# Thirteen unread matrix products are taken out of TensorE's waits in a two-block transformer kernel

## The diff under test

The suffixes are taken off the list, and the code that read them goes. The order of all other steps, their banks and their waits stay.

```diff
-pw2_1@5 k3_0@4 h3_0@2 q3_0@1 q3_1@6 h3_1@7 sh2_1@4 pw2_0@2 k3_1@5 ss3_1@1736*4.1 sx2_3@2450 z2@3 ss3_0@6251
-sx2_2@4073*3.4 pw2_3@2 w3@6 sh3_0@0 ss3_3@1457 sx3_1@3260*1.3 pw2_2@4 ss3_2@1253 sx3_0@6740*4.6 ht3_0@5 ab2_0@2
+pw2_1@5 k3_0@4 h3_0@2 q3_0@1 q3_1@6 h3_1@7 sh2_1@4 pw2_0@2 k3_1@5 ss3_1@1736 sx2_3@2450 z2@3 ss3_0@6251
+sx2_2@4073 pw2_3@2 w3@6 sh3_0@0 ss3_3@1457 sx3_1@3260 pw2_2@4 ss3_2@1253 sx3_0@6740 ht3_0@5 ab2_0@2
...
-at3_1@0*1.0 at3_0@7 ut2@3 y3_1@6 y3_0@1
+at3_1@0 at3_0@7 ut2@3 y3_1@6 y3_0@1
...
-    fills_of = {w.partition("@")[0]: [int(n) for n in w.partition("*")[2].split(".")] for w in TENSOR_ORDER if "*" in w}
...
-                if name in fills_of:
-                    count, b = fills_of[name]
-                    before = [use for use in bank_uses[b] if tensor_names.index(use[0]) < tensor_names.index(name)]
-                    wait_for(pe, emptied_by(*before[-1]))
-                    for _ in range(count):
-                        pe.matmul(psum[:, b, 0:P], ident[:, :], ident[:, :], start=True, stop=True)
```

## The program it belongs to

```python
def reference(...):
    x = L0_attn_y                                  # 16 x 256 x 128
    xn = _layernorm(x)
    s = _L0_attn_ref(xn, ...)                      # 16 heads of 64, softmax(q k^T / 8) v, projection
    g = _silu(_L0_ffn_ref(xn, ...))                # relu MLP, width 512
    x = x + s * g
    xn = _layernorm(x)
    s = _L1_attn_ref(xn, ...)                      # binarized weights, 16 heads of 8
    g = _silu(_L1_ffn_ref(xn, ...))                # ternary weights, gelu, layernorm, width 512
    return x + s * g
```

## Baseline

| what | before |
|---|---|
| median of 3 runs | 136.21 us (135.53 to 136.49) |
| the profiled execution's own time | 134.99 us |
| span of its slowest core (core 7) | 133.4 us |
| spans of the eight cores | 131.3 to 133.4 us |
| mean granted TensorE clock of the cores | 0.992 to 1.000 |
| busy: PE, DVE, ACT, POOL (core 7) | 122.3, 109.5, 100.8, 42.5 us |
| the unread products on core 7 (13, as 26 records) | from 103.6 to 128.4 us of the span |

### Profiler output for the unedited kernel

How to read it: one execution, slowest core, us unless ns; L and a number is a source line. 1 busy time by engine, 2 the same in 40 slices (tenths; PEclk the granted TensorE clock), 3 DMA queues, 4 the chain that set the end, 5 groups by cost and what they waited for, 6 DMA issues and landing times.

```text
span 133.4 us, 4306 instructions; the slowest of 8 cores (131.3 to 133.4 us)
## 1 busy us (share of the span) xinstructions
PE 122.3 (92%) x1242; PEld 98.8 (74%) x1242; DVE 109.5 (82%) x254; ACT 100.8 (76%) x285; POOL 42.5 (32%) x53
## 2 busy tenths in 40 slices
PE   5996999999999999999999999899799698899981
PEld 5985897898769976999989679666567575566660
DVE  0255999997898999669998699998899999987463
ACT  2318799999999997799999998200999877779720
POOL 6603941030012000003013995660203868300040
PEclk9999999999999999999999999999999999999999
DMA  2969992000000000000000000000000000000002
GB/s 53 256 228 335 286 267 84 0 5 0 0 5 2 0 7 0 0 5 2 0 5 0 10 0 0 7 0 0 0 0 7 0 0 0 5 2 0 5 2 79
DMA packets 3190, 5.53 MB, mean 41 GB/s; under 512 B 352, under 2 KB 1504, under 8 KB 3168
## 3 DMA queue, kind: packets, MB, share of 16 engines
q1 hardware_dynamic: 2736, 4.20, 10.4%
q10 hardware_dynamic: 432, 1.07, 2.8%
HBM read 5.00 MB, written 0.26 MB: 39 GB/s over the span
## 4 chain that ended last, share of the span: by engine, by line
PE 75%; DMA 7%; issue 6%; DVE 5%; ACT 4%; DVEq 0%; ACTq 0%; SPq 0%
PE psum L526 11%; PE psum L548 11%; PE psum L515 10%; DMA qk_rest_sb<-qk_rest 7%; PE psum L601 6%; PE psum L476 5%; PE psum L477 5%; PE psum L478 5%; PE psum L678 3%; PE psum L691 3%; PE psum L577 3%; ACT probs_t L869 3%; PE psum L746 2%; PE psum L701 2%; PE psum L658 1%
## 5 line engine op out<-in xcount | busy, mean ns | idle before, releaser
L863 ACT ACTIVATE probs<-psum,neg_max 128x256 f32<-128x256 f32 x64 | 30.2, 511 | 2.1 <-DVE neg_max L1087 1.9
L869 ACT ACTIVATE probs_t<-psum 128x512 f32<-128x512 f32 x32 | 16.9, 609 | 12.7 <-PE psum L678 12.6
L1087 DVE TENSOR_REDUCE neg_max<-psum 128x2 f32<-128x512 f32 x32 | 20.8, 685 | 3.0 <-PE psum L515 2.9
L1095 DVE TENSOR_REDUCE max_wide<-psum 128x2 f32<-128x512 f32 x32 | 20.4, 681 | 0.1
L410 POOL TENSOR_TENSOR inv_wide<-row_inv,ones 128x256 f32<-128x256 f32 x8 | 4.9, 622 | 39.8 <-DVE row_inv L1101 36.0
L526 PE MATMUL psum<-ident,probs 128*128 128x128 f32 x128 | 16.9, 274 | 0.0
L863 ACT ACTIVATION_READ_ACCUMULATOR probs<-psum,neg_max 128x1 f32 x64 | 15.5, 242 | 0.0
L526 PEld LDWEIGHTS psum<-ident,probs 128*128 128x128 f32 x128 | 14.3, 141 | 1.4 <-issue 0.7
L548 PE MATMUL psum<-probs_t,v_rows 128*32 128x256 f32 x256 | 14.6, 380 | 0.4 <-DVE probs_t L971 0.4
L800 ACT ACTIVATE probs_t<-psum 128x512 f32<-128x512 f32 x22 | 12.8, 629 | 0.7 <-PE psum L526 0.6
L548 PEld LDWEIGHTS psum<-probs_t,v_rows 128*32 128x32 f32 x256 | 8.3, 110 | 5.4 <-issue 0.8
(11 more groups left out here) (206 smaller groups left out, 319.9 us busy)
## 6 DMA issues: line engine op xcount, KB each, us to landing
qk_rest_sb<-qk_rest SPq DMA_DIRECT2D x2, 256.0 KB, 9.6
wv_raw<-wv ACTq DMA_DIRECT2D x1, 512.0 KB, 9.3
wo_t<-wo SPq DMA_DIRECT2D x1, 512.0 KB, 11.1
wqk_xt<-wqk_t SPq DMA_DIRECT2D x1, 512.0 KB, 14.3
wqk_x<-wqk_rows SPq DMA_DIRECT2D x1, 512.0 KB, 13.6
qk_first_sb<-qk_first ACTq DMA_DIRECT2D x1, 274.0 KB, 4.0
x_rows<-y SPq DMA_DIRECT2D x2, 128.0 KB, 6.7
qk_rest_sb<-qk_rest ACTq DMA_DIRECT2D x1, 256.0 KB, 9.9
```

The costliest lines, as they stand in the source:

```text
L863: last = act.activation(probs[:, h % RP, t, :], src[:, t * TOKENS:(t + 1) * TOKENS], ACT.Exp, bias=neg_max[:, h, t:t + 1], accum_out=row_s ...
L869: act.activation(to, src, ACT.Exp).then_inc(own, 1)
L1087: dve.tensor_reduce(neg_max[:, h, :], src.rearrange("p (t k) -> p t k", t=TILES), AX.X, ALU.max, negate=True).then_inc(own, 1)
L1095: dve.tensor_reduce(max_wide[:, seq_of(i), u // 2, :, at], src.rearrange("p (t k) -> p t k", t=TILES), AX.X, ALU.max, negate=True).then_in ...
```

## Timing with the edit

Change in run time: +2.7%.

| | before | after |
|---|---|---|
| median | 135.53 us (5 runs, 134.96 to 136.49) | 139.08 us (5 runs, 138.68 to 147.18) |
| ratio | | 1.0271, 95% interval 1.021 to 1.0332 |
| profiled execution: time, span of its slowest core | 134.99, 133.4 us (core 7) | 139.05, 137.5 us (core 1) |
| spans of the eight cores | 131.3 to 133.4 us | 132.6 to 137.5 us |

The ratio is of undisturbed runs, so it is not that of the two medians: the run of 147.18 us (two cores at a mean clock of 0.82) and that of 139.08 us (one die 2% longer than the other) are not in it. The kernel without the thirteen products is slower by 2.7%, about 3.6 us.

A forecast was written before the change was run, and what follows sets the result against it. From 103 to 130 us TensorE trades banks with VectorE's maxima and ScalarE's exponentials, and the slowest core sets the time. Base 136.2 us, less 0.4 direct saving, plus 2.0 for a clock fall, gives 137.8 us, range 135.5 to 139.6.

The forecast's parts named there:

- The clock will fall, on some of the eight cores: Thinned waits, 103 to 130 us: TensorE's clock falls to 1.2 GHz on at least some cores; slower by over 1%, chance 0.54.
- The first four products cost nothing: First emptied wait: TensorE still waits 0.49 us for GpSimd after these products, so removing them saves nothing there.
- Direct saving of 0.4 us: Removing the products frees 0.3 us before the last flipped scores and 0.1 us at the other three groups together.
- 0.3 us for the four products at 116 us: They end at 117.01, the exponential at 116.49; with about 0.25 us for the release, 0.3 us come free.
- 2.0 us for the fall: Stretch like 108 to 112 us: 3.02 us of work doubled adds 3.0 us, gaps absorb a third, 2.0 us more.
- The strongest way to the other side: Thinned stretch still active enough, full clock holds as before 128 us: 135.8 us, within 1% (chance of within 1%: 0.40).

## Review

### Why the prediction was right, and where its sizes were off

The forecast was slower, 137.8 us with a range of 135.5 to 139.6; measured were 139.08 us against 135.53, ratio 1.0271. The way and the mechanism were right, the size was not: the forecast rise was 1.6 us, the measured one 3.6 us. That the two times lie only 1.3 us apart is in part the base, which was taken at 136.2 us and measured 135.53 with more runs.

**The main cause** is TensorE's granted clock. Without the unread products TensorE was busy only 1.59 us of the 3.50 from 103.0 to 106.5 us on the core that then ended last (2.49 us with them), its clock fell from 2.4 to 1.2 GHz at 107.2 us and stayed there to about 124.3 us. Between the same two steps that core took 28.66 us; in the same execution a core whose clock held took 24.07 us, and in the kernel before the same core took 24.07 us. With the waits kept and only the products left out the kernel took 139.14 us, and with the four products of the first wait alone put back it took 136.26 us, ratio 1.0003 (0.9962 to 1.0044). The Trainium skill, "TensorE: Matmul & The Clock Gate", section "A second HAM failure mode: psum-queue depth-cycling", tells of a kernel in which TensorE idles briefly but often between groups of matmuls that cycle through PSUM banks, until the clock swings between its two levels. This trace agrees in that short waits were enough: the longest single wait ahead of the fall on that core was 1.33 us, and the clock was 0.50 from 108 to 124 us. On that core it fell once in this part and did not swing.

**The clock will fall, on some of the eight cores: right.** It fell on six, and the slowest core set the time. The reading came from one core of the kernel before whose clock dropped when its last work thinned out to 0.27 us of 2.00 (granted clock 0.81). That core had all but run out of work, so the row did not show that a stretch of short waits does the same, and two cores with such a stretch held their clock. The forecast had put 0.40 on no change.

**The first four products cost nothing: right.** TensorE waited 0.49 us for GpSimd behind them, and 1.39 us without them, for the same step on the same core.

**Direct saving of 0.4 us: too large.** Between the two steps core 7 took 24.31 us with the products and 24.07 us without, at full clock both times, 0.24 us less. Core 2, the other one that held its clock, took 24.06 and then 24.11 us and gained nothing. With them five cores took 24.06 or 24.07 us, and three 24.31 to 24.33 us. So the products cost some cores about 0.25 us at most and the others nothing.

The largest part of the forecast, 0.3 us for the four products at 116 us (called those before the last flipped scores; two more such steps follow), was measured at 0.09 us on core 7: from the transposed scores before them to the transposed scores behind them it took 117.05 - 113.24 = 3.81 us with them,

```profile
113.24 0.51 PE L678 MATMUL psum<-qk_high_w 32*128 32x256 f32 x8 [0.38 <-issue]
117.05 0.51 PE L678 MATMUL psum<-qk_high_w 32*128 32x256 f32 x8
```

and 116.85 - 113.13 = 3.72 us without. On core 1 of the kernel before it took 3.72 us with the products in place. The forecast estimated 0.25 us from the end of the exponential to the start of TensorE. Without the products the exponential ended at 115.77 + 0.62 = 116.39 us and TensorE started at 116.85 us, 0.46 us later. So about 0.2 us of what looked like the products' length is there without them; the trace does not say what fills it.

**2.0 us for the fall: too small, because of its length.** The forecast priced one fall of 4 us. The slowest core spent 17 us at the lower level and lost 28.66 - 24.07 = 4.6 us. Per microsecond the forecast was too dear: 2.0 us for 4, where 4.6 us for 17 are measured, and 26.14 - 24.07 = 2.1 us for the 6.8 us of the cores with a mean clock of 0.87 (2 x 0.13 x 26.14). That is about 0.3 us lost per microsecond at half clock, since part of the lost time goes into waits that were there anyway. These two errors, too short and too dear, partly cancel. With a 17 us fall at 0.27 and no direct saving the sum is 135.53 + 4.6 = 140.1 us, 1.0 us above the median. Cores do not reach this part together: in the profiled executions the span of the slowest core grew by 4.1 us, from 133.4 us on a core that took 24.31 us for this part to 137.5 us on one that reached it 0.2 us earlier and took 28.66 us.

The length could have been doubted from the same rows, since the stretches behind the first also lose their products. With the nine later products put back and the first four left out, the kernel took 138.01 us, and in the profiled execution the early falls lasted about 3.5 us instead of 7 or 17. In its other executions they were in part longer (mean clocks down to 0.946).

**The strongest way to the other side,** that the thinned stretch is active enough everywhere, came true on two of eight cores. With eight cores and the slowest counting, it would have to be true on all.

### What to carry to other kernels

Before taking out work that nobody reads, look at how busy TensorE stays in the stretch without it, and not only at whether the work lies on the path: thirteen products worth about 0.25 us of path kept a clock whose fall cost 4.6 us on the slowest core. When the clock falls in a stretch with more thin waits behind it, price the whole of that stretch, not one wait. And a kernel's time is that of its slowest core: without the products the kernel is 3.6 us slower, and in the profiled execution two of eight cores had a long fall, of 4.6 us each. Short falls, of 1.4 to 1.6 us each, on about half of the cores went with a median 0.4 us higher, inside the noise, with the first four products put back alone, and 0.9 us higher with only the four products at 116 us left out.

Look, too, at the whole span of a core before its lateness is put down to the change: with all but the first four products in place the slowest core of the profiled execution had a fall between 8 and 13 us, where nothing had been changed. It reached the changed part at 106.54 us, at least 1.3 us behind the others, and lost less there than three of them.

### What the runs showed of the hardware that was not expected

- The same program at the same point falls on some cores and not on others: six fell and two did not in one execution, although TensorE's work before it was alike (from 103.0 to 106.5 us, 1.59 us busy of 3.50 on core 1, which fell, and 1.54 us on core 7, which did not). What decides between them is not shown.
- The lengths come in steps: mean clocks of 0.93, 0.87 and 0.70 over the part, which is about 3.5, 6.8 and 17 us at the lower level. Nothing between 6.8 and 17 us was seen in the profiled executions. In another execution of the kernel without the products two cores had a mean clock of 0.960 over spans of 137.8 and 137.3 us, about 11 us at the lower level in all, so lengths between them are not excluded.
- No single wait was long: on the slowest core, none from 103 us to the fall was over 1.33 us.
- A few cores fall where nothing was changed: three of 48 profiled ones had the clock at its lower level for 3.4 us between 8 and 19 us, and reached the changed part late, at 105.95 to 106.54 us.
- At the lower level TensorE reads as busier: 4.00 us of 4.00 from 120 to 124 us on the slowest core after, against 3.68 us of 4.00 on the same core before. The busy share alone would have read as a better filled engine.
